# One-hots of a group split in two: the key part at the head of VectorE's tick, the lane part at its end

## The diff under test

`group_onehots` made the key part and then the lane part at the head of an even tick. It becomes two functions: `group_keys` stays at the head, `group_lanes` comes behind the tick's item one-hots, node part, checks and adds, and ahead of `finish`. The signal `s_hot` stays on the lane part. The operations, their sizes and their number are the same.

```diff
-            def group_onehots(m):
+            def group_keys(m):
                 if m >= 2:
                     dve.wait_ge(s_cnt, 2 * (m - 1))
-                for o0, o1, of, iotas in ((0, KEYW, key, iota_key), (KEYW, KEYW + P, lane, iota_lane)):
-                    last = nc.vector.tensor_tensor(
-                        hot[:, m % 2, :, o0:o1, :],
-                        of[:, m * HB:(m + 1) * HB].rearrange("p (q g) -> p q g", g=2).unsqueeze(2).broadcast_to([P, 2, o1 - o0, 2]),
-                        iotas[:, :, :].unsqueeze(1).broadcast_to([P, 2, o1 - o0, 2]), ALU.is_equal)
-                last.then_inc(s_hot, 1)
+                nc.vector.tensor_tensor(
+                    hot[:, m % 2, :, 0:KEYW, :],
+                    key[:, m * HB:(m + 1) * HB].rearrange("p (q g) -> p q g", g=2).unsqueeze(2).broadcast_to([P, 2, KEYW, 2]),
+                    iota_key[:, :, :].unsqueeze(1).broadcast_to([P, 2, KEYW, 2]), ALU.is_equal)
+
+            def group_lanes(m):
+                nc.vector.tensor_tensor(
+                    hot[:, m % 2, :, KEYW:KEYW + P, :],
+                    lane[:, m * HB:(m + 1) * HB].rearrange("p (q g) -> p q g", g=2).unsqueeze(2).broadcast_to([P, 2, P, 2]),
+                    iota_lane[:, :, :].unsqueeze(1).broadcast_to([P, 2, P, 2]), ALU.is_equal).then_inc(s_hot, 1)
...
-            group_onehots(0)
+            group_keys(0)
+            group_lanes(0)
...
                 if t < PAIRS and t % 2 == 0 and t // 2 + 1 < HOTS:
-                    group_onehots(t // 2 + 1)
+                    group_keys(t // 2 + 1)
                 if t + 2 in ITEM_AT:
...
                 if t in SUM_ADD_AT:
                     add_sums(SUM_ADD_AT[t])
+                if t < PAIRS and t % 2 == 0 and t // 2 + 1 < HOTS:
+                    group_lanes(t // 2 + 1)
                 if t - 1 in FINAL_AT:
                     finish(f)
```

## What the kernel has to compute

```python
h = jnp.maximum(_layernorm(x, axis=-1), 0.0)
agg_src  = segment_sum(h[src], dst, num_segments=6250)
agg_edge = segment_sum(edge_attr_128, dst, num_segments=6250)
x = x + relu(concatenate([h, agg_src, agg_edge], axis=1) @ W.T + b)
```

## Where the time went without the edit

| | us |
|---|---|
| median of three runs | 504.32 |
| lowest, highest | 503.64, 505.49 |
| profiled execution | 503.73 |
| its span | 501.9 |
| TensorE (PE) busy | 425.3 (85%) |
| VectorE (DVE) busy | 365.4 (73%) |
| ScalarE (ACT) busy | 306.7 (61%) |
| GpSimd (POOL) busy | 360.3 (72%) |

### Profiler output for the unedited kernel

One profiled execution on the slowest core, in us unless ns is written; L12 is line 12 of the kernel. 1 busy time (PEld: TensorE's weight loads), 2 busy tenths in 40 slices (PEclk: granted clock), 3 DMA queues, 4 the chain that ended last, 5 costly groups with the idle time before them and its releaser, 6 DMA issues.

```text
span 501.9 us, 14020 instructions
## 1 busy us (share of the span) xinstructions
PE 425.3 (85%) x5380; PEld 352.9 (70%) x5380; DVE 365.4 (73%) x949; ACT 306.7 (61%) x594; POOL 360.3 (72%) x340
## 2 busy tenths in 40 slices
PE   0103078889999999999999999999999999999995
PEld 0102056658888887878787878787887878787894
DVE  5895458797878677777777787877777687877722
ACT  6758625476767657565675665566756565665620
POOL 2647677787778777877777777778777777787820
PEclk9999989999999999999999999999999999999999
DMA  8955313356667576667667668776676677657221
GB/s 216 255 167 146 95 55 111 112 166 220 192 182 231 177 219 215 208 200 215 199 202 220 183 177 251 210 215 171 216 237 181 192 222 211 218 174 212 59 60 28
DMA packets 74523, 90.61 MB, mean 181 GB/s; under 512 B 7687, under 2 KB 69192, under 8 KB 74455
## 3 DMA queue, kind: packets, MB, share of 16 engines
q1 hardware_dynamic: 63099, 68.21, 45.4%
q0 software_dynamic: 10720, 21.20, 14.6%
q10 hardware_dynamic: 636, 0.27, 0.3%
HBM read 83.24 MB, written 6.40 MB: 179 GB/s over the span
## 4 chain that ended last, share of the span: by engine, by line
PE 76%; DVE 11%; ACT 4%; issue 3%; POOL 2%; DMA 2%; DVEq 1%; SPq 0%; ACTq 0%
PE bank L1106 33%; PE bank L1137 18%; PE bank L1068 11%; PE bank L1096 5%; PE bank L1123 2%; POOL counts L509 2%; PE bank L1083 2%; PE bank L1124 2%; DVE hot L881 1%; ACT hx L580 1%; DMA gathered<-in_dst 1%; PE bank L1043 1%; DMA counts<-in_src,start_i 1%; ACT counts L644 1%; DVEq L856 1%
## 5 line engine op out<-in xcount | busy, mean ns | idle before, releaser
L509 POOL DMA_INDIRECT gathered<-h_dram,idx x300 | 325.1, 1084 | 94.9 <-issue 94.0
L644 ACT CAST counts<-bank 128x490 f16<-128x490 f32 x408 | 231.6, 573 | 77.2 <-PE bank L1137 68.1
L1106 PE MATMUL bank<-counts,h 128*128 128x240 f16 x1666 | 225.5, 265 | 0.0
L1106 PEld LDWEIGHTS bank<-counts,h 128*128 128x128 f16 x1666 | 161.0, 97 | 14.6
L1137 PE MATMUL bank<-hot 128*128 128x245 f16 x816 | 157.2, 274 | 7.5 <-ACT counts L644 3.4
L881 DVE TENSOR_TENSOR hot<-key,iota_key 128x980 f16<-128x980 f16 x204 | 135.6, 664 | 29.1 <-PE bank L1137 26.5
L1137 PEld LDWEIGHTS bank<-hot 128*128 128x128 f16 x816 | 70.4, 99 | 35.1 <-issue 18.1
L881 DVE TENSOR_TENSOR hot<-lane,iota_lane 128x512 f16<-128x512 f16 x204 | 85.6, 419 | 0.0
L869 DVE TENSOR_TENSOR agg<-agg,bank 128x128 f32 x96 | 27.4, 285 | 59.1 <-PE bank L1096 49.1
L633 ACT COPY part<-bank 128x128 f32<-128x128 f32 x96 | 25.4, 265 | 64.2 <-PE bank L1068 45.7
L1068 PE MATMUL bank<-edge_rows,onehot 128*32 128x128 f32 x1662 | 60.4, 277 | 0.1
(11 more groups left out here) (135 smaller groups left out, 277.1 us busy)
## 6 DMA issues: line engine op xcount, KB each, us to landing
edge_rows<-in_edge_attr SPq DMA_DIRECT2D x69, 768.0 KB
gathered<-h_dram,idx POOLq DMA_INDIRECT x300
x_ring<-in_x SPq DMA_DIRECT2D x11, 256.0 KB
result<-x_ring SPq DMA_DIRECT2D x11, 256.0 KB
hx<-in_x SPq DMA_DIRECT2D x6, 448.0 KB, 6.9
h_dram<-h SPq DMA_DIRECT2D x6, 448.0 KB
counts<-in_dst SPq DMA_DIRECT2D x1, 414.0 KB
gathered<-in_dst SPq DMA_DIRECT2D x1, 384.0 KB
```

Source lines behind the costliest of these rows:

```text
L509: pool.indirect_dma_start(out=dest, out_offset=None, in_=table, in_offset=bass.IndirectOffsetOnAxis(ap=index, axis=0)).then_inc(done, 16)
L644: nc.scalar.copy(counts[s % 2][:, :, 2 * GN * n:2 * GN * (n + 1)], cnt[t % 2][:, 0:2 * KEYW].rearrange("p (n a) -> p a n", a=TILES)).then_ ...
L1106: last = nc.tensor.matmul(sums[s % 2][:, 0:SBN], h16[:, n // 2, n % 2, :], counts[s % 2][:, n // 2, :], start=(n == 0), stop=(n == SUMS - 1))
```

## A guess before measuring

The prediction took TensorE to bound the long counting stretch. To 504.3 us it added 6 us for late weight loads, giving 510 us, less about 1 us hidden by item or final work: 509 us, range 504 to 515 us.

## On the chip

The kernel now needs 2.3% more time.

The changed kernel took 515.99 us (median of four runs, 515.26 to 516.46), the kernel before 504.20 us (503.64 to 505.49): a ratio of 1.0229, 95% interval 1.0206 to 1.0252. It is slower by 11.8 us.

What follows compares the result with a forecast made beforehand.

Steps and rivals of the forecast that it cites:

- TensorE is the limit, and a late hand-over of one-hots goes into the time: Long counting stretch: TensorE, busy 98.5 of 100 us, sets the time and has no reserve to catch up a late load.
- Little is to be won: TensorE's weight load waited 9.1 us for one-hots in all, and finishing the lanes later does not shorten that.
- Item one-hots ahead of the lanes cost about 0.12 us in each of 48 ticks, 6 us: Even ticks with an item two ticks later: weight load 0.1 to 0.2 us late, about 48 x 0.12 = 6 us.
- An add ahead of the lanes is covered by the slack: 47 even ticks with an item's add: lane part delayed 0.3 us at most, covered by slack unless the add waits.
- Checks and node parts in the first ticks, about 1 us lost and as much won: First ticks: VectorE's checks and node parts ahead of the lanes cost perhaps 1 us; sooner node parts may return it.

## Review

### Why the prediction was wrong, though its direction was right

The prediction was 509 us with a range of 504 to 515 us; the measured 516.0 us lies above it.

- **TensorE is the limit, and a late hand-over of one-hots goes into the time: right.** TensorE's waits for one-hots grew by 13.8 us (13.2 to 27.0) and the time by 11.8 us. Key part, lane part and pair matmul each take as long as before.
- **Little is to be won: right.** With the lane parts late only in the 147 even ticks that have neither item one-hots nor a register read, the kernel took 503.73 us against 504.24 us, no difference that the interval (0.9978 to 1.0001) sets apart. The 9.1 us that the prediction took for all of TensorE's waits are those of its weight loads from 130 to 470 us; over all counting ticks it is 13.2 us, 2.2 of them ahead of the very first pair.
- **Item one-hots ahead of the lanes cost about 0.12 us in each of 48 ticks, 6 us: right mechanism, term too small.** With the lanes late in 44 of these ticks alone the kernel took 512.27 us, 8.0 us more, 0.18 us for each. The sum was read from one tick, in which 0.57 us of slack lay between the end of the lane part and the start of the weight load that needs it. In the changed kernel that load waited 0.15 us, as forecast. But the slack in the kernel before ran from 0.05 to 2.37 us over the 44 ticks. Counted from the start of the key part, and with only these ticks late, the load comes later by 6.3 us in all in the 11 ticks with 0.05 to 0.33 us of slack, by 2.7 us in the 10 with 0.40 to 0.51, by 1.6 us in the 10 with 0.57 to 0.64, and by 0.2 us in the 13 with 0.96 or more: 10.8 us, of which 8.0 reach the time. Why slack was short is in part open. Of the 14 ticks whose waits grew by 0.39 us or more each (7.8 us in all; the other 30 made 2.1), six lie right behind an even tick with a register read (every such tick with item one-hots did so) and one behind a `finish`; five lie where no sums of counts fall into the tick or the one behind it, though two others at such places show no longer wait; two fit neither. This sorting is read from the traces; no run took one sort alone.
- **An add ahead of the lanes is covered by the slack: right for most ticks, and the step that failed for 12.** The prediction priced the add as 0.3 us at most and said "unless the add itself waits", without looking at what an add can wait for. In one add of four VectorE first reads four base registers. The trace of before showed it, in one such tick, as 1.00 us idle ahead of the add, put down to "issue". With the lanes late in these 12 ticks alone the kernel took 509.82 us, 5.6 us more than the 504.24 us of the kernel before, where the prediction had nothing. With the whole change but the registers read a tick sooner, it took 512.17 us, 3.8 us less than 515.99 us. With an add alone in between, the lane part starts 0.37 us later on average and costs nothing.
- **Checks and node parts in the first ticks, about 1 us lost and as much won: right in sum.** The key part of the tenth set of one-hots starts at 103.03 us after and 103.30 us before, and in these first 8 even ticks no load waited for one-hots in either kernel.

The main cause of the 11.8 us: `s_hot`, for which TensorE waits, hangs on the lane part, and in 56 of 203 even ticks the change put work ahead of it that in most of them is longer than the slack. That is two item operations of 0.67 us in 44 ticks (8.0 us measured alone; 31 of them had less than 0.67 us of slack), and base register reads with an add in 12 ticks (5.6 us measured alone; the load waited longer in 8 of them).

### What to carry to other kernels

What stands ahead of an operation that signals the limiting engine is paid by that engine as soon as the slack is used up; so price everything that comes in between, idle time put down to "issue" and register reads too, not the tile operations alone. Work out the slack over all ticks of a kind, not in the cleanest one, since it differed here from 0.05 to 2.37 us among 44 ticks with the same work. Where a position in the order is only costly beside certain work, deciding it by tick shows which work that is: here the 32 even ticks with an add whose registers were there took the new order for free.

### What the runs showed of the hardware

Reading four base registers can keep VectorE idle for about a microsecond: in the 12 even ticks with such a read the idle time ahead of the add in the changed kernel was 1.00 to 1.34 us in seven, 0.42 to 0.53 us in four, and 0.09 us in the one where item one-hots came in between. The changed kernel's trace has 25 reads (TENSOR_LOAD of `base_i`, 308 to 600 ns, median 343 ns) and 94 register operations of 183 ns each behind them, about four to a read. In the tick whose add starts at 157.27 us the read ran beside the key part. Of the 1.34 us between the key part's end and the add, 0.76 us passed until the last of the register operations was over; the add came another 0.59 us later, 0.40 of which the profile puts down to "issue" and which stay unexplained. So more of this gap is register operations than anything else, and the read itself is not in it. The Trainium skill, page "DMA: Bandwidth & Descriptors", section "Latency and other measured facts", gives a floor of about 600 ns for a `tensor_load`. Here the median is 343 ns, below it, and only the longest comes to 600 ns, so for these reads the measurement decides.
